# A cross-attention and mixture-of-experts kernel: the experts' stage rebuilt around its slots, with the last expert's second product done tile by tile

## The chip, the cores and the metric

The kernel runs on one core of one Trainium2 chip. The metric is the device time of one execution in microseconds (us), the median of several runs. A profile is one further execution, with its own time beside the span that it shows.

## What is computed

The reference has two layers. The first adds to x (8 batches of 256 tokens, 256 features) an mLSTM-like attention of the normed tokens over the context, with 8 heads, gates and a causal decay. The second is a mixture of 8 experts over all 2048 tokens:

```
logits = xf @ Wr + br
topv, topi = top_k(logits, 2);  gates = softmax(topv)
cap = N * 2 / 8 = 512           # slots of an expert, filled in order of tokens
xg  = xpad[buf]                 # the tokens in an expert's slots
h   = gelu(xg @ W1[e] + b1[e]); out = h @ W2[e] + b2[e]
final[token of slot] += out * gate of slot
x = x + final
```

W1 is 256 x 1024 and W2 1024 x 256 for each expert. All is float32.

## The kernel before

All engines' programs are written out by hand, each in its own block, with counting semaphores between them (`wait_ge` on one side, `then_inc` on the other). Nothing is scheduled by a tool: the order on each engine and in each queue is the order of the code.

**First stage** (up to about 190 us): the attention over 16 tiles of 128 tokens, and behind it, two tiles at a time, the norm, the router and the placing. GpSimd writes each token's row (256 normed features, its number, its first expert and its two gates) by an indirect DMA to one of 4096 slots in DRAM (tensor `slots`, 512 for each expert), line 432. The tokens after the attention go to the output tensor (lines 296 to 298), onto which the experts' results are then added. Expert 0's weights are loaded and split into a high part and a rest (`w_hi`, `w_lo`) in this stage.

**Experts' stage**, the one that the change touches, for e = 0 to 7:

- SP (SyncE's queue) loads, `load_expert(e)` (lines 300 to 313), the 512 slots of the expert into `xg[:, e % 2]` as four tiles of 128, and its bias b2 broadcast to all partitions into `b2_b`. For e >= 2 the load waits until the expert two back has been turned (`xg_turned`), its gates have been made (`weights_ready`) and its results have been scattered (`res_out`), since the scatter takes its row numbers from the same `xg`. Behind it in the queue stand the eight pieces of the next weights, 128x512 each (`load_piece`), into `w_raw`, each of which waits for the piece of the expert before to be split.
- TensorE turns the slots, `turn_slots(e)` (lines 1023 to 1036), with 8 transposes of 128x128 into `ps_x` (tile by tile, both halves of the features of each). For e >= 1 this stands after round 5 of the expert before.
- ScalarE makes `x_hi` of it (line 562, one instruction of 128x1024), VectorE the rest `x_lo` (line 790), both as fp32r, so that three products stand for one in float32.
- A round is one j of 8. `hidden(g)` (line 1054) does the first product for 128 of the 1024 hidden features and all 512 slots: 6 matmuls of 512 columns into one of two halves of `ps_s`. ScalarE applies Gelu (`g_f`, line 572) and makes `g_hi` (line 582), VectorE makes `g_lo` (line 830), each in one of three buffers. `output(g - 2)` (line 1071) does the second product two rounds later: for each of four tiles of slots 3 matmuls of 256 columns, summed over the eight rounds in four banks (`ps_a` twice, `ps_o`, `ps_f`). So all four tiles are finished in the last round of an expert.
- In each round ScalarE and VectorE also split one piece of the next expert's weights (`w_hi` line 578, `w_lo` line 823). The table for Gelu is loaded by a line of its own ahead of expert 0 (line 565).
- VectorE makes the gates of the slots (`slot_weights(e)`, lines 793 to 805) and the results (`results(e)`, line 814): res = product x gate + acc, a tile at a time, in round 1 of the expert behind.
- GpSimd (lines 442 to 468) gathers the present rows of the output by four indirect DMAs into `acc` (line 453) after the scatters of the expert before have landed, makes bias x gate (`bias_w`, line 459), waits for all four gathers, adds both (line 463), and scatters the four tiles of `res` (line 466) as they come. One `acc` and one `res` serve all experts.

## Time and profile before

| | us |
|---|---|
| median of 3 runs | 410.96 |
| lowest, highest | 410.91, 413.53 |
| the profiled execution's own time | 411.04 |
| its span | 409.3 |
| TensorE busy (matmuls) | 320.9 |
| VectorE, ScalarE, GpSimd busy | 238.1, 199.3, 229.2 |

The span is what the profile's clock shows from the first to the last instruction; the execution's own time is 1.74 us longer. The experts' stage is the part from about 190 us on. All row times are us from the start of the span. In rows PE is TensorE's matmuls and PEld its weight loads, DVE is VectorE, ACT ScalarE, POOL GpSimd, SPq the queue of DMAs that SyncE issues. A name such as `xg<-slots` is output and input. The granted clock is TensorE's, as a share of 2.4 GHz.

### The profile page before, as it was taken

What the parts mean: (1) busy time and instruction counts of PE and PEld (TensorE: products, weight loads), DVE (VectorE), ACT (ScalarE), POOL (GpSimd) and SP (SyncE); (2) the same over time, 40 slices, a digit from 0 to 9 for tenths busy, and PEclk for the clock granted to TensorE, in tenths of its full rate; (3) what the DMA queues carried; (4) which work ended last, traced back from release to release, by engine and by line L of the source; (5) the groups of instructions that cost most, each with busy time, mean ns of one, the idle gap of its engine ahead of it and who ended that gap; (6) DMA issues with size and microseconds to landing.
All of it is one profiled execution on the core that took longest, in us unless ns stands there. A gap on an engine that the chain in (4) does not pass through costs nothing.

```text
span 409.3 us, 6229 instructions
## 1 busy us (share of the span) xinstructions
PE 320.9 (78%) x2089; PEld 258.5 (63%) x2097; DVE 238.1 (58%) x632; ACT 199.3 (49%) x373; POOL 229.2 (56%) x273
## 2 busy tenths in 40 slices
PE   0798398898888953601799999999999999999940
PEld 0664264556465632501598989888888988989840
DVE  7641437789999997640365656465575646654220
ACT  1353366776647510110466665656555656664410
POOL 5260602443576658474660486665856668486680
PEclk9997579999999985555699999999999999999995
DMA  6920390000012111813432181552807236020100
GB/s 206 358 75 2 130 308 0 27 26 27 26 54 78 54 52 52 260 54 85 146 106 77 53 277 53 146 185 96 259 36 233 88 128 215 22 85 19 53 37 14
DMA packets 35256, 43.00 MB, mean 105 GB/s; under 512 B 4466, under 2 KB 28736, under 8 KB 35224
## 3 DMA queue, kind: packets, MB, share of 16 engines
q1 hardware_dynamic: 29656, 32.84, 25.3%
q0 software_dynamic: 4608, 9.53, 6.5%
q8 instruction: 17, 0.28, 0.3%
q10 hardware_dynamic: 960, 0.23, 0.3%
q14 instruction: 15, 0.12, 0.1%
HBM read 30.71 MB, written 14.81 MB: 111 GB/s over the span
## 4 chain that ended last, share of the span: by engine, by line
PE 41%; DMA 13%; issue 13%; POOL 10%; DVE 9%; ACT 9%; SPq 1%; POOLq 0%; DVEq 0%; ACTq 0%
PE ps_s L1054 14%; PE ps_a L1071 6%; DMA xg<-slots 6%; POOL out_dram L466 4%; DMA out_dram<-res,xg 4%; POOL slots L432 4%; ACT q_diag L492 4%; PE ps_f L1071 3%; PE ps_o L1071 3%; DMA x_all<-in_x_dram 3%; PE ps_x L1034 2%; DVE res L814 2%; PE ps_s L888 2%; PE ps_x L965 2%; DVE row L732 2%
## 5 line engine op out<-in xcount | busy, mean ns | idle before, releaser
L572 ACT ACTIVATE g_f<-ps_s,b_cols 128x512 f32<-128x512 f32 x64 | 44.1, 688 | 69.5 <-PE ps_s L1054 69.5
L823 DVE TENSOR_TENSOR w_lo<-w_raw,w_hi 128x512 fp32r<-128x512 f32 x56 | 41.4, 739 | 59.2 <-ACT w_hi L578 59.2
L466 POOL DMA_INDIRECT out_dram<-res,xg x32 | 34.2, 1068 | 43.2 <-DVE res L814 35.9
L830 DVE TENSOR_TENSOR g_lo<-g_f,g_hi 128x512 fp32r<-128x512 f32 x64 | 48.1, 752 | 12.3 <-ACT g_hi L582 10.2
L1054 PE MATMUL ps_s<-x_hi,w_hi 128*128 128x512 f32 x128 | 52.1, 407 | 2.5 <-DVE x_lo L790 2.5
L1054 PE MATMUL ps_s<-x_lo,w_hi 128*128 128x512 f32 x128 | 51.3, 401 | 0.0
L453 POOL DMA_INDIRECT acc<-out_dram,xg x32 | 34.2, 1068 | 30.5 <-DMA out_dram<-res,xg 16.1
L1054 PE MATMUL ps_s<-x_hi,w_lo 128*128 128x512 f32 x128 | 51.2, 400 | 0.0
L432 POOL DMA_INDIRECT slots<-row,slot_i x32 | 31.9, 998 | 21.3 <-DVE row L778 13.2
L582 ACT ACTIVATE g_hi<-g_f 128x512 fp32r<-128x512 f32 x64 | 39.8, 622 | 0.3
L1071 PE MATMUL ps_a<-w_lo,g_hi 128*128 128x256 f32 x128 | 36.2, 283 | 0.0
L459 POOL TENSOR_SCALAR bias_w<-b_b,gate_w 128x256 f32<-128x256 f32 x32 | 35.9, 1135 | 0.3
L1071 PE MATMUL ps_a<-w_hi,g_hi 128*128 128x256 f32 x128 | 36.1, 282 | 0.0
L1071 PE MATMUL ps_a<-w_hi,g_lo 128*128 128x256 f32 x128 | 36.0, 281 | 0.0
L578 ACT ACTIVATE w_hi<-w_raw 128x512 fp32r<-128x512 f32 x56 | 34.8, 621 | 0.0
L888 PE MATMUL ps_s<-q_diag,xcT 128*128 128x512 f32 x64 | 33.6, 650 | 0.3 <-ACT q_diag L492 0.3
L463 POOL TENSOR_TENSOR acc<-acc,bias_w 128x256 f32<-128x256 f32 x32 | 28.3, 914 | 2.9 <-DMA acc<-out_dram,xg 2.6
L677 DVE TENSOR_TENSOR cmat<-ps_s,decay 128x1024 f32<-128x1024 f32 x16 | 19.5, 1221 | 16.2 <-PE ps_s L888 11.9
L1054 PEld LDWEIGHTS ps_s<-x_hi,w_hi 128*128 128x128 f32 x128 | 24.8, 194 | 5.9 <-issue 2.9
L1054 PEld LDWEIGHTS ps_s<-x_lo,w_hi 128*128 128x128 f32 x128 | 24.6, 192 | 5.9
L528 ACT ACTIVATE decay<-ps_a 128x1024 f32<-128x1024 f32 x16 | 16.4, 1024 | 21.6 <-PE ps_a L941 21.4
L492 ACT ACTIVATE q_diag<-xcT 32x256 f32<-32x256 f32 x64 | 26.3, 410 | 1.2
(195 smaller groups left out, 762.2 us busy)
## 6 DMA issues: line engine op xcount, KB each, us to landing
w_raw<-in_L_ffn_W_dram SPq DMA_DIRECT2D x64, 256.0 KB, 6.0
slots<-pad_row SPq DMA_DIRECT2D x1, 4160.0 KB, 14.8
xg<-slots SPq DMA_DIRECT2D x7, 520.0 KB, 3.6
x_all<-in_x_dram SPq DMA_DIRECT2D x4, 512.0 KB, 9.8
c_all<-in_ctx_dram SPq DMA_DIRECT2D x4, 512.0 KB, 9.9
out_dram<-x_all SPq DMA_DIRECT2D x8, 256.0 KB, 2.1
b_b<-in_L_ffn_b_dram SPq DMA_DIRECT2D x8, 128.0 KB, 5.3
xg<-slots SPq DMA_DIRECT2D x4, 130.0 KB, 2.2
```

The costliest lines, as they stand in the source:

```text
L432: nc.gpsimd.indirect_dma_start(slots, bass.IndirectOffsetOnAxis(ap=slot_i[:, b % 2, c:c + 1], axis=0), row[:, b % ROWS, i, :], None, bound ...
L459: last = nc.gpsimd.tensor_scalar(bias_w[:, t, :], b2_b[:, e % 2, :], gate_w[:, e % 2, t:t + 1], None, ALU.mult)
L466: nc.gpsimd.indirect_dma_start(out_rows, bass.IndirectOffsetOnAxis(ap=xg[:, e % 2, t, TOKEN:TOKEN + 1].bitcast(U32), axis=0), res[:, t, :] ...
L492: last = nc.scalar.activation(q_diag[DH * j:DH * (j + 1), u % 2, :, j, :], xcT[DH * j:DH * (j + 1), u, 0:KC, :], ACT.Copy)
L572: nc.scalar.activation(g_f[:, g % 3, :], ps_s[:, (g % 2) * CAP:(g % 2 + 1) * CAP], ACT.Gelu, bias=b1_cols[:, g:g + 1]).then_inc(gelu_done, 1)
L578: nc.scalar.activation(w_hi[(e + 1) % 2][:, j, :], w_raw[:, j, :], ACT.Copy).then_inc(w_hi_ready, 1)
L582: nc.scalar.activation(g_hi[:, g % 3, :], g_f[:, g % 3, :], ACT.Copy).then_inc(g_hi_ready, 1)
L823: nc.vector.tensor_tensor(w_lo[(e + 1) % 2][:, j, :], w_raw[:, j, :], w_hi[(e + 1) % 2][:, j, :].bitcast(F32), ALU.subtract).then_inc(w_lo ...
L830: nc.vector.tensor_tensor(g_lo[:, g % 3, :], g_f[:, g % 3, :], g_hi[:, g % 3, :].bitcast(F32), ALU.subtract).then_inc(g_lo_ready, 1)
L888: last = mm(ps_s[:, k * 512:(k + 1) * 512], xcT[:, u, KC + k, :], q_diag[:, u % 2, k, :, :].rearrange("p j s -> p (j s)"), start=True, sto ...
L1054: last = mm(bank, a, b[:, s, k, :], start=(n == 0), stop=(n == 3 * KC - 1))
L1071: last = mm(out_bank(t), a[:, g % 3, cols], b, start=(j == 0 and n == 0), stop=(j == HJ - 1 and n == 2))
```

## The change

- `token` (3 buffers) takes a copy of the slots' token numbers, made by VectorE in `slot_weights`; gather and scatter take their rows from it. The load of an expert's slots no longer waits for `res_out`, and it stands ahead of the expert's eight weight pieces.
- All eight experts' b2 come in one broadcast load (`b2_b` has room for E) behind expert 1's slots.
- GpSimd makes `bias_w` first in each round, ahead of its wait for the scatters and ahead of the gather; the instruction now has two operations, mult and add of 0.0. Each of the four gathers has a semaphore of its own, and each tile's add waits for its own.
- The slots are turned half by half (all four tiles of features 0 to 127, then 128 to 255), and `x_hi`, `x_lo` and the waits of an expert's first product go by halves.
- `g_hi` and `g_lo` have eight buffers instead of three. In expert 7 the eight first products follow each other, and then `output_by_tile(t)` does the whole second product of one tile of slots after the other; VectorE's result of a tile waits for that tile alone.
- The written-out table load of Gelu is gone; the compiler's own stands ahead of the first Gelu.

```diff
             def load_expert(e):
                 if e >= 2:
-                    sp.wait_ge(xg_turned, e - 1)
+                    sp.wait_ge(xg_turned, KC * (e - 1))
                     sp.wait_ge(weights_ready, e - 1)
-                    sp.wait_ge(res_out, 16 * TT * (e - 1))
...
-                if e >= 2:
-                    sp.wait_ge(acc_ready, TT * (e - 1))
-                sp.dma_start(b2_b[:, e % 2, :], b2[e:e + 1, :].broadcast_to([P, D])).then_inc(b2_in[e % 2], 16)
...
             load_expert(1)
+            sp.dma_start(b2_b[:, :, :], b2.rearrange("(a e) d -> a e d", a=1).broadcast_to([P, E, D])).then_inc(b2_in, 16)
             for e in range(2, E):
+                load_expert(e)
                 for j in range(PIECES):
                     load_piece(e, j)
-                load_expert(e)
...
             for e in range(E):
...
+                pool.wait_ge(weights_ready, e + 1)
+                for t in range(TT):
+                    last = nc.gpsimd.tensor_scalar(bias_w[:, t, :], b2_b[:, e, :], gate_w[:, e % 2, t:t + 1], 0.0,
+                                                   ALU.mult, ALU.add)
+                link(last)
                 if e >= 1:
                     pool.wait_ge(res_out, 16 * TT * e)
                     pool.wait_ge(res_ready, TT * e)
...
-                pool.wait_ge(acc_in, 16 * TT * (e + 1))
-                for t in range(TT):
+                    pool.wait_ge(acc_in[t], 16 * (e + 1))
                     nc.gpsimd.tensor_tensor(acc[:, t, :], acc[:, t, :], bias_w[:, t, :], ALU.add).then_inc(acc_ready, 1)
...
             def x_high(e):
-                act.wait_ge(xg_turned, e + 1)
-                if e >= 2:
-                    act.wait_ge(ffn1_done, HJ * (e - 1))
-                nc.scalar.activation(x_hi[:, e % 2, :, :], ps_x[:, :].rearrange("p (k s) -> p k s", k=KC), ACT.Copy
-                                     ).then_inc(x_hi_ready, 1)
-
-            nc.scalar.preload_act_table_set("gelu_and_others")
+                for k in range(KC):
+                    act.wait_ge(xg_turned, KC * e + k + 1)
+                    if e >= 2:
+                        act.wait_ge(ffn1_done, HJ * (e - 1))
+                    nc.scalar.activation(x_hi[:, e % 2, k, :], ps_x[:, k * CAP:(k + 1) * CAP], ACT.Copy).then_inc(x_hi_ready, 1)
...
+                nc.vector.tensor_copy(token[:, e % 3, :], xg[:, s, :, TOKEN].bitcast(U32))
...
             def results(e):
                 for t in range(TT):
-                    if t == 0:
+                    if e == E - 1:
+                        dve.wait_ge(ffn2_done, HJ * e + t + 1)
+                    elif t == 0:
                         dve.wait_ge(ffn2_done, HJ * (e + 1))
...
+            def output_by_tile(t):
+
+                e, s = E - 1, (E - 1) % 2
+                pe.wait_ge(res_ready, TT * (e - 1) + t + 1)
+                for j in range(HJ):
+                    piece, at = PIECES // 2 + j // 2, (j % 2) * D
+                    hi, lo = w_hi[s][:, piece, at:at + D], w_lo[s][:, piece, at:at + D]
+                    if t == 0:
+                        pe.wait_ge(g_lo_ready, HJ * e + j + 1)
+                        pe.wait_ge(w_lo_ready, PIECES * e + piece + 1)
+                    for n, (a, b) in enumerate(((g_hi, hi), (g_hi, lo), (g_lo, hi))):
+                        last = mm(out_bank(t), a[:, j, t * P:(t + 1) * P], b, start=(j == 0 and n == 0),
+                                  stop=(j == HJ - 1 and n == 2))
+                last.then_inc(ffn2_done, 1)
...
-            for g in range(E * HJ + LAG):
-                if g < E * HJ:
-                    hidden(g)
-                if g >= LAG:
+            for g in range(E * HJ):
+                hidden(g)
+                if LAG <= g < (E - 1) * HJ + LAG:
                     output(g - LAG)
                 if g % HJ == 5 and g // HJ + 1 < E:
                     turn_slots(g // HJ + 1)
+            for t in range(TT):
+                output_by_tile(t)
```

How the change moves instructions. SP's queue, experts 1 to 3, before (`w_raw` is the weight pieces, `b_b` the broadcast bias):

```order
L310 DMA xg<-slots 128x4x260
L313 DMA b_b<-in_L_ffn_b_dram 128x256
L277 DMA w_raw<-in_L_ffn_W_dram 128x512 [waits w_lo_ready] x4
L281 DMA w_raw<-in_L_ffn_W_dram 128x2x256 [waits w_lo_ready] x4
L310 DMA xg<-slots 128x4x260 [waits res_out,weights_ready,xg_turned]
L313 DMA b_b<-in_L_ffn_b_dram 128x256 [waits acc_ready]
L277 DMA w_raw<-in_L_ffn_W_dram 128x512 [waits w_lo_ready] x4
```

And SP's queue at the same place after:

```order
L311 DMA xg<-slots 128x4x260
L319 DMA b_b<-in_L_ffn_b_dram 128x2048
L311 DMA xg<-slots 128x4x260 [waits weights_ready,xg_turned]
L279 DMA w_raw<-in_L_ffn_W_dram 128x512 [waits w_lo_ready] x4
L283 DMA w_raw<-in_L_ffn_W_dram 128x2x256 [waits w_lo_ready] x4
L311 DMA xg<-slots 128x4x260 [waits weights_ready,xg_turned]
L279 DMA w_raw<-in_L_ffn_W_dram 128x512 [waits w_lo_ready] x4
```

Expert 2's slots now stand ahead of its weight pieces and no longer wait for `res_out`; the small bias loads are one.

GpSimd from the scatters of one expert to those of the next, before (the DMA rows are the scatter, the gather, the scatter):

```order
L466 DMA out_dram<-res,xg 2048x256 [waits res_ready] x4
L453 DMA acc<-out_dram,xg 128x256 [waits res_out,res_ready,b2_in1,xg_in1]
L453 DMA acc<-out_dram,xg 128x256 x3
L459 TENSOR_SCALAR bias_w<-b_b,gate_w 128x256 [waits weights_ready]
L459 TENSOR_SCALAR bias_w<-b_b,gate_w 128x256 x3
L463 TENSOR_TENSOR acc<-acc,bias_w 128x256 [waits acc_in,pool_link]
L463 TENSOR_TENSOR acc<-acc,bias_w 128x256 x3
```

GpSimd, the same stretch after:

```order
L460 DMA out_dram<-res,token 2048x256 [waits res_ready] x4
L445 TENSOR_SCALAR bias_w<-b_b,gate_w 128x256 [waits weights_ready]
L445 TENSOR_SCALAR bias_w<-b_b,gate_w 128x256 x3
L452 DMA acc<-out_dram,token 128x256 [waits res_ready,res_out,pool_link]
L452 DMA acc<-out_dram,token 128x256 x3
L457 TENSOR_TENSOR acc<-acc,bias_w 128x256 [waits acc_in0]
L457 TENSOR_TENSOR acc<-acc,bias_w 128x256 [waits acc_in1]
L457 TENSOR_TENSOR acc<-acc,bias_w 128x256 [waits acc_in2]
L457 TENSOR_TENSOR acc<-acc,bias_w 128x256 [waits acc_in3]
```

The four biases went ahead of the gather, and with them its wait for `res_out`; the adds wait one by one.

TensorE at the end of the last expert, before: the last first product's end and the second product of one round, which goes through all four banks (`ps_a` twice, `ps_o`, `ps_f`):

```order
L1054 MATMUL ps_s<-x_lo,w_hi1 128x512
L1071 MATMUL ps_a<-w_hi1,g_hi 128x256 [waits g_lo_ready]
L1071 MATMUL ps_a<-w_lo1,g_hi 128x256
L1071 MATMUL ps_a<-w_hi1,g_lo 128x256
L1071 MATMUL ps_a<-w_hi1,g_hi 128x256
L1071 MATMUL ps_a<-w_lo1,g_hi 128x256
L1071 MATMUL ps_a<-w_hi1,g_lo 128x256
L1071 MATMUL ps_o<-w_hi1,g_hi 128x256
```

And after, TensorE at the end of the first products and the start of tile 0:

```order
L1051 MATMUL ps_s<-x_lo,w_hi1 128x512
L1051 MATMUL ps_s<-x_hi,w_hi1 128x512 [waits gelu_done]
L1051 MATMUL ps_s<-x_hi,w_lo1 128x512
L1051 MATMUL ps_s<-x_lo,w_hi1 128x512
L1051 MATMUL ps_s<-x_hi,w_hi1 128x512
L1051 MATMUL ps_s<-x_hi,w_lo1 128x512
L1051 MATMUL ps_s<-x_lo,w_hi1 128x512
L1082 MATMUL ps_a<-w_hi1,g_hi 128x256 [waits w_lo_ready,g_lo_ready,res_ready]
L1082 MATMUL ps_a<-w_lo1,g_hi 128x256
L1082 MATMUL ps_a<-w_hi1,g_lo 128x256
L1082 MATMUL ps_a<-w_hi1,g_hi 128x256 [waits w_lo_ready,g_lo_ready]
```

First products now stand behind first products, and the second product stays in one bank for all eight rounds before it goes to the next.

## Rows read from the trace of the kernel before

**Rows 1.** waits of TensorE from 130 to 410 us: waited for, us in total, times, longest
```profile
PE ps_x L1034 <- DMA xg<-slots: 21.3, 7, 16.2
```

**Rows 2.** windows: stretch, us, busy of PE, PEld, DVE, ACT, POOL, granted clock, DMA share, GB/s
```profile
226.50:362.00 135.50, 130.35 (x840) 117.60 (x839) 80.85 (x134) 81.14 (x137) 91.01 (x87) 1.00 0.44 142
```

**Rows 3.** chain that ended last, in order of time: start, us, what
```profile
231.96 2.67 DMA out_dram<-res,xg
234.70 3.59 DMA xg<-slots
238.34 1.09 PE ps_x L1034 x8
239.43 1.39 PE ps_s L1054 x6
...
242.25 1.40 PE ps_s L1054 x6
...
262.64 1.09 PE ps_x L1034 x8
...
393.27 0.88 DVE res L814 x2
```

**Rows 4.** timeline of all engines, 176 to 201 us: start, us, engine, instruction
```profile
176.28 1.28 ACT L565 ACT_TABLE_LOAD   x1
...
192.54 2.12 PE L1034 MATMUL ps_x<-ident,xg 128*128 128x128 f32 x8 [16.19 <-DMA xg<-slots]
...
193.97 0.29 PEld L1034 LDWEIGHTS ps_x<-ident,xg 128*128 128x128 f32 x2 [0.16 <-DMA xg<-slots]
194.70 1.02 ACT L562 ACTIVATE x_hi<-ps_x 128x1024 fp32r<-128x1024 f32 x1 [17.14 <-PE ps_x L1034]
195.83 1.22 DVE L790 TENSOR_TENSOR x_lo<-ps_x,x_hi 128x1024 fp32r<-128x1024 f32 x1 [14.63 <-ACT x_hi L562]
196.97 0.15 DVE L801 SCALAR_TENSOR_TENSOR gate_w<-xg 128x4 f32<-128x4 f32 x1
...
197.20 0.77 PE L1054 MATMUL ps_s<-x_hi,w_hi 128*128 128x512 f32 x1 [2.53 <-DVE x_lo L790]
...
200.14 0.69 ACT L572 ACTIVATE g_f<-ps_s,b_cols 128x512 f32<-128x512 f32 x1 [4.41 <-PE ps_s L1054]
```

**Rows 5.** windows at the start of the experts' stage
```profile
200.00:202.00 2.00, 2.00 (x6) 1.55 (x5) 0.62 (x2) 1.72 (x3) 1.69 (x2) 0.50 0.40 117
204.00:206.00 2.00, 2.00 (x16) 1.91 (x15) 1.68 (x3) 2.00 (x4) 2.00 (x3) 1.00 0.26 83
```

**Rows 6.** timeline of GpSimd (POOL), 226 to 400 us
```profile
227.93 1.09 POOL L466 DMA_INDIRECT out_dram<-res,xg  x1 [16.57 <-DVE res L814]
...
374.80 1.09 POOL L466 DMA_INDIRECT out_dram<-res,xg  x1 [2.90 <-DVE res L814]
...
378.77 0.97 POOL L466 DMA_INDIRECT out_dram<-res,xg  x1 [0.30 <-issue]
...
386.89 3.94 POOL L459 TENSOR_SCALAR bias_w<-b_b,gate_w 128x256 f32<-128x256 f32 x4
390.92 2.83 POOL L463 TENSOR_TENSOR acc<-acc,bias_w 128x256 f32<-128x256 f32 x4
394.58 1.09 POOL L466 DMA_INDIRECT out_dram<-res,xg  x1 [0.84 <-DVE res L814]
...
398.56 0.97 POOL L466 DMA_INDIRECT out_dram<-res,xg  x1 [0.30 <-issue]
```

**Rows 7.** groups by line and form: count, then busy us and mean ns, then idle before
```profile
L459 POOL TENSOR_SCALAR bias_w<-b_b,gate_w 128x256 f32<-128x256 f32 x32 | 35.9, 1135 | 0.3
...
L463 POOL TENSOR_TENSOR acc<-acc,bias_w 128x256 f32<-128x256 f32 x32 | 28.3, 914 | 2.9 <-DMA acc<-out_dram,xg 2.6
```

**Rows 8.** line L453, 381 to 396 us: ns min/median/max, first and last start; landings
```profile
L453 POOL DMA_INDIRECT acc<-out_dram,xg x4: 998/1006/1060, 381.9 to 385.8; - x4
...
DMA to landing us min/median/max: 2.8/2.8/4.0
```

More of the change, by code:

```diff
@@ L193, in build_program @@
         g_f = sb("g_f", [P, 3, CAP], F32)
-        g_hi = sb("g_hi", [P, 3, CAP], F32R)
-        g_lo = sb("g_lo", [P, 3, CAP], F32R)
+        g_hi = sb("g_hi", [P, HJ, CAP], F32R)
+        g_lo = sb("g_lo", [P, HJ, CAP], F32R)
         acc = sb("acc", [P, TT, D], F32)
@@ L198, in build_program @@
         res = sb("res", [P, TT, D], F32)
-        b2_b = sb("b2_b", [P, 2, D], F32)
+        b2_b = sb("b2_b", [P, E, D], F32)
+        token = sb("token", [P, 3, TT], U32)
         gate_w = sb("gate_w", [P, 2, TT], F32)
@@ L788, in x_low @@
             def x_low(e):
-                dve.wait_ge(x_hi_ready, e + 1)
-                nc.vector.tensor_tensor(x_lo[:, e % 2, :, :], ps_x[:, :].rearrange("p (k s) -> p k s", k=KC),
-                                        x_hi[:, e % 2, :, :].bitcast(F32), ALU.subtract).then_inc(x_lo_ready, 1)
+                for k in range(KC):
+                    dve.wait_ge(x_hi_ready, KC * e + k + 1)
+                    nc.vector.tensor_tensor(x_lo[:, e % 2, k, :], ps_x[:, k * CAP:(k + 1) * CAP],
+                                            x_hi[:, e % 2, k, :].bitcast(F32), ALU.subtract).then_inc(x_lo_ready, 1)
             def slot_weights(e):
@@ L827, in _ @@
                 dve.wait_ge(g_hi_ready, g + 1)
-                if g >= 3:
-                    dve.wait_ge(ffn2_done, g - 2)
-                nc.vector.tensor_tensor(g_lo[:, g % 3, :], g_f[:, g % 3, :], g_hi[:, g % 3, :].bitcast(F32), ALU.subtract
+                if g >= HJ:
+                    dve.wait_ge(ffn2_done, g - HJ + 1)
+                nc.vector.tensor_tensor(g_lo[:, g % HJ, :], g_f[:, g % 3, :], g_hi[:, g % HJ, :].bitcast(F32), ALU.subtract
                                         ).then_inc(g_lo_ready, 1)
@@ L1025, in turn_slots @@
                     pe.wait_ge(xg_in[e % 2], 16 * ((e + 1) // 2))
-                if e >= 1:
-                    pe.wait_ge(x_lo_ready, e)
+                    pe.wait_ge(x_lo_ready, KC * e)
                 else:
                     pe.wait_ge(placed, NBATCH)
-                for t in range(TT):
-                    if e == 0:
-                        pe.wait_ge(xg_first[t], 16)
-                    for k in range(KC):
+                for k in range(KC):
+                    for t in range(TT):
+                        if e == 0 and k == 0:
+                            pe.wait_ge(xg_first[t], 16)
                         last = nc.tensor.transpose(ps_x[:, k * CAP + t * P:k * CAP + (t + 1) * P],
                                                    xg[:, e % 2, t, k * P:(k + 1) * P], ident[:, :])
-                last.then_inc(xg_turned, 1)
+                    last.then_inc(xg_turned, 1)
             def hidden(g):
@@ L1070, in output @@
                     for n, (a, b) in enumerate(((g_hi, hi), (g_hi, lo), (g_lo, hi))):
-                        last = mm(out_bank(t), a[:, g % 3, cols], b, start=(j == 0 and n == 0), stop=(j == HJ - 1 and n == 2))
+                        last = mm(out_bank(t), a[:, g % HJ, cols], b, start=(j == 0 and n == 0), stop=(j == HJ - 1 and n == 2))
+                last.then_inc(ffn2_done, 1)
[11 more added lines that the diff above has]
+                                  stop=(j == HJ - 1 and n == 2))
                 last.then_inc(ffn2_done, 1)
@@ L1082, in _ @@
                     turn_slots(g // HJ + 1)
+            for t in range(TT):
+                output_by_tile(t)
 _INS = ["x", "ctx_1024", "L0_xattn_igate_w", "L0_xattn_igate_b", "L0_xattn_fgate_w", "L0_xattn_fgate_b",
```

35 lines of the change are left out of this document (14 added, 21 removed).

## The prediction

> **What bounds the kernel now.** I read the views from the coarse to the fine: first the waits of TensorE, then its busy time by stretch, then the chain that ended last, and last the timelines of the three places that it passes. TensorE's waits in the experts' stage name one releaser, the load of an expert's slots: 21.3 us in seven waits, the longest 16.2 us [rows 1]. That longest one lies before expert 0, where no product could run anyway; the other six make 21.3 - 16.2 = 5.1 us. Between expert 0's last rounds and expert 7 TensorE is busy 130.35 of 135.5 us [rows 2], and the missing 5.15 us are those six waits: nothing else stops it there. The chain shows one of them in order: the last scatter of an expert's results lands, only then is the load of the slots of the expert after next issued, 3.59 us later it has landed, and only then can TensorE turn it [rows 3]. From that turn to the next one it is 262.64 - 238.34 = 24.30 us [rows 3]; without the wait it would be eight rounds of 242.25 - 239.43 = 2.82 us and one turn of 1.09 us, 23.65 us.
>
> The chain leaves TensorE at two ends. At the start of the stage the turn, the two splits of the tokens and the first product stand one behind the other: turn 192.54, x_hi 194.70, x_lo 195.83, first product 197.20 [rows 4]. The clock granted to TensorE is 0.50 of full speed (1.2 GHz) then and still at 200 to 202 us, and 1.00 (2.4 GHz) from 204 us at the latest [rows 5]; before it TensorE had stood still for 16.2 us. At the end, all four tiles of expert 7 are finished together, the first result starts at 393.27 [rows 3], and four scatters follow: the first scatter starts at 394.58, the last at 398.56 [rows 6], and from there to the end of the span it is 409.3 - 398.56 = 10.7 us, which the change doesn't touch.
>
> **The slots' load.** The tokens' numbers are copied to a tile of their own, so the load no longer waits until the scatters have landed. What it still waits for (the turn and the gates of the expert two back) has happened about one expert earlier, and it is issued ahead of the eight weight pieces, not behind them. It thus runs more than a whole expert's 24 us ahead of the turn that needs it; even at twice 3.59 us [rows 3] it is early. What is late next? The weight pieces are released by the same w_lo as before, one every 2.82 us instead of in a burst behind the slots' load, so they come no later; the bias broadcasts vanish from SP's queue but for one of 1 MB before expert 2's slots, for which GpSimd now waits ahead of expert 0's gather; it stood idle 16.57 us before expert 0's first scatter [rows 6], which covers that. The next to be late could be GpSimd's round, so I work it out. In expert 6 to 7 it went from the first scatter at 374.80 to the end of the adds at 390.92 + 2.83 = 393.75, 18.95 us [rows 6]; with the slower adds and biases of the middle experts (914 and 1135 ns instead of 708 and 985 [rows 6, 7]) 0.8 + 0.6 us more, and with a gather that lands late some 1 us: about 21.4 us. The new order takes the landing wait of 381.9 - 379.7 = 2.1 us out [rows 6, 8] (the biases run in it) and puts the gather's landing in its place. That is under 23.65 us: the round stays hidden, and the six waits go whole. Term: **-5.1 us**.
>
> **The start.** The tokens go in two halves. TensorE turns half 0 of all four tiles first, the last tile being there at 193.97 [rows 4], so half 0 is turned at about 194.3; x_hi of a half costs half of its 1.02 us and 0.1 us of fixed cost, x_lo half of its 1.22 us and the same [rows 4] (estimates), and between the engines lies 0.1 us, as there: 194.35 + 0.61 + 0.1 + 0.71 + 0.13 = 195.9. The first product starts 197.20 - 195.9 = 1.3 us earlier. Half 1 is ready at about 196.5, before the three products of half 0 are through: the six of the first block took 200.14 - 197.20 = 2.9 us at the low clock, three take 1.5 us. If the clock rises as much earlier as the products start, the gain is 1.3 us; if it rises when it did, those 1.3 us are worked at half speed and the gain is 0.65 us; a rise at the very first product would give half of the 4.8 to 6.8 us that now pass at the low clock after 197.20 [rows 4, 5], so at least 2.4 us more. I take the first, as the rise followed the products' start: **-1.3 us**. In the later experts the halves lie under products: no cost. The eight copies of the token numbers on VectorE (some 0.15 us each, as its small operation at 196.97 [rows 4]) lie in its idle time.
>
> The table load of Gelu is no longer written out; it now falls between x_hi and the first Gelu. It took 1.28 us [rows 4]. ScalarE has from 195.5 to the end of the first product, 200.14 - 1.3 = 198.8, so 3.3 us are free and I cost it at nothing. The Trainium skill ("ScalarE: Activation LUTs", section "What ACT_TABLE_LOAD costs") puts a switch at 1.28 us for the load and some 1.38 us of drain on top; that would be 2.66 us, still under 3.3 us, but by the rule a first block at the high clock (1.4 us instead of 2.9) would leave 1.8 us, and 0.9 us would stand in the path; this trace shows no drain beside the load, which ran in an idle stretch.
>
> **The end.** The last expert's first products now run back to back (1.39 us each [rows 3]), then the second product tile by tile: 8 x (2.82 - 1.39) / 4 = 2.9 us a tile. ScalarE needs some 1.3 us for Gelu and g_hi (0.69 [rows 4], and 0.61 as for the half of x_hi), just under 1.39 us, so TensorE ends when it did, just before 393.27 [rows 3], and by its own schedule has tile 0 done 3 x 2.9 = 8.7 us earlier. Tile 0's last three products wait for g_lo of the last block, some 2.1 us after it (0.69 + 0.61 + 0.7 and the gaps), when TensorE gets there after 7 x 0.36 = 2.5 us: a stall of a few tenths at most, and not in the path as the next lines show. That suggests that three of the four scatters could leave early. But tile 0 also needs its accumulator, and here GpSimd's order decides. Its last scatter of expert 6 ends at 378.77 + 0.97 = 379.74 [rows 6]. Then come the four biases, now ahead of the gather (their gates have been there since expert 6's sixth round, so their wait costs nothing): 4 x 1.135 = 4.54 us by the group's mean [rows 7], to 384.3. The four gathers start at 384.4, the last at 388.35, done at 389.35 (pitch as in [rows 6, 8]). They land 2.8 us after their start, one of them 4.0 [rows 8], so the last is in at 391.15. The adds: 2.83 us for four [rows 6], 389.4 to 392.2. Only then comes the first scatter, at 392.25 instead of 394.58, and the last one 3.98 us later at 396.2: 2.3 us earlier. The result of tile 3 (393.7) is in time for it. Term: **-2.3 us**. Bounds: were GpSimd free, only tile 3's result would decide, 393.8 instead of 398.56, -4.7 us; if the last gather takes 4.0 us and the adds the 914 ns of the group's mean, -1.2 us.
>
> Of the bias there is one unknown: it now has a second operation, mult and then add of 0.0. No GpSimd instruction of two operations on 256 elements is in the trace. Its nearest rows are the one-operation form, 1135 ns, and the add of two tiles, 914 ns [rows 7]; I take 1135 and keep 0.7 to 1.6 us. I also take the mean, not the 985 ns of the last expert (386.89, 3.94 us for four [rows 6]), since VectorE's g_lo now come twice as densely over them. That is the Trainium skill's rule too ("SBUF — State Buffer", section "Who interferes with whom"): a VectorE instruction with two SBUF inputs contends with a GpSimd instruction that reads SBUF. By the rule absent the end term would be 2.9 us, not 2.3; the trace agrees as far as it goes, adds and biases being quicker in the last expert, where VectorE is idle.
>
> **Sum.** 1.3 + 5.1 + 2.3 = 8.7 us off the profiled execution's own 411.04 us: 402.3 us (span 400.6). The median of the runs is 410.96 us, as good as the same base.
>
> **Rivals.**
> 1. *The bias on GpSimd becomes the bound: slower than before.* A round of GpSimd is 5.0 us of scatters, 4 biases, 5.0 us of gathers [rows 6, 8] and some 4.6 us of landing and adds at 914 ns, 14.6 + 4b. From expert 0's first scatter, 227.93 [rows 6] and so 226.6 after the start's gain, seven rounds and 3.98 + 10.7 us make the end. It passes 409.3 us when a round is 24.0 us, so b over 2.35 us, twice today's. At 2.6 us a bias: 226.6 + 7 x 25.0 + 14.7 = 416.3, 418 us. For it: the form isn't in the trace, and this engine's biases with one tile to read are dearer than its adds with two. Against it: nothing says that an added 0.0 doubles it. 4%.
> 2. *Another wait takes the place of the slots' load* (weights, or half splits at the turn): 411.04 - 1.3 - 2.3 = 407.4 us. For: the turn is tight. Against: no other wait of TensorE stands in rows 1 and 2, and GpSimd's round has 2 us of room. 8%.
> 3. *The end gives nothing*: the accumulator of expert 7 comes as late as before, by a slow gather or back-to-back products that wait for Gelu (0.1 us of room each): 404.6 us. 12%.
> 4. *The end gives all*, gather and adds faster than I read: 411.04 - 1.3 - 5.1 - 4.7 = 399.9 us. 10%.
> The forecast keeps 66%; the clock's rise moves it by 0.65 us up or some 2.4 us down.
>
> **The numbers.** Low: 411.04 - 2.0 - 5.1 - 3.9 = 400.0 us. High: to reach into rival 3 with the clock's smaller gain and a little of rival 2, 405.5 us. One per cent is 4.1 us and about what a measurement of this kernel tells from no change: faster by more than that needs under 406.9 us, forecast and rivals 3 and 4, 88%; rival 2 is within it, 8%; rival 1 is slower, 4%.
>
> **What would show it.** Right: in the profile of the changed kernel TensorE's waits for the slots' load past expert 0 are gone and turns are 23.6 to 23.8 us apart; the first product starts 3.3 to 3.5 us after the first turn (before 4.66 us); in the last expert the results of tiles 0 to 2 are written ahead of TensorE's end, each released by GpSimd's add, not by TensorE. Wrong: biases over 1.6 us; turns still over 24 us apart with another releaser; the last scatter's start less than 1 us or more than 4 us closer to TensorE's end; a Gelu that waits for the table.

## The result and the profile after

| | before | after |
|---|---|---|
| median of 4 runs, us | 411.05 (410.91 to 413.53) | 401.5 (400.03 to 402.41) |
| ratio of the times | | 0.9748, 95% interval 0.9717 to 0.978 |
| the profiled execution's own time, its span | 411.04, 409.3 | 400.03, 398.3 |

The change is 2.5% faster, by 9.6 us in the medians and by 11.0 us between the two profiled executions. The forecast was 402.3 us.

The places after, in the order of the prediction. Waits of TensorE from 130 us on, of the experts' stage alone, answering to [rows 1]:

```profile
PE ps_x L1030 <- DMA xg<-slots: 17.0, 2, 16.4
...
PE ps_s L1051 <- DVE x_lo L784: 0.7, 1, 0.7
```

Both of the waits for the slots' load lie before expert 0 (16.4 us, and 0.6 us for its second pair of tiles). The six later ones are gone, and from expert 0's last rounds into expert 7 TensorE never stands still, as against [rows 2]:

```profile
217.00:362.00 145.00, 145.00 (x942) 132.05 (x941) 90.70 (x159) 92.08 (x161) 90.81 (x96) 1.00 0.41 127
```

The timeline of TensorE at a turn after, and at one of before with a wait:

```profile
235.49 0.28 PE L1068 MATMUL ps_f<-w_hi,g_lo 128*128 128x256 f32 x1
235.61 1.03 PE L1030 MATMUL ps_x<-ident,xg 128*128 128x128 f32 x8
236.40 0.48 PE L1051 MATMUL ps_s<-x_hi,w_hi 128*128 128x512 f32 x1
```

```profile
237.16 0.29 PE L1071 MATMUL ps_f<-w_hi,g_lo 128*128 128x256 f32 x1
238.34 1.09 PE L1034 MATMUL ps_x<-ident,xg 128*128 128x128 f32 x8 [0.89 <-DMA xg<-slots]
239.18 0.48 PE L1054 MATMUL ps_s<-x_hi,w_hi 128*128 128x512 f32 x1
```

From the last product ahead of the turn to the first one behind it it is 0.91 us after and 2.02 us before: 1.11 us for a wait shown as 0.89. The undisturbed turn starts 0.12 us behind the matmul before it (235.61 against 235.49), though that one's record is 0.28 us long. After a wait this overlap is lost (0.17 us), and the turn takes 0.84 us to the next product instead of 0.79. So this wait costs what the view shows plus 0.22 us. The turns now stand 23.47 us apart (23.46 to 23.47 in all six intervals); before it was 24.54 us in the mean (24.30 to 24.69).

The start of the stage, in the timeline of all engines, answering to [rows 4], and the clock in windows, answering to [rows 5]:

```profile
191.50 0.73 PE L1030 MATMUL ps_x<-ident,xg 128*128 128x128 f32 x2 [16.39 <-DMA xg<-slots]
192.80 1.68 PE L1030 MATMUL ps_x<-ident,xg 128*128 128x128 f32 x6 [0.57 <-DMA xg<-slots]
193.66 0.60 ACT L557 ACTIVATE x_hi<-ps_x 128x512 fp32r<-128x512 f32 x1 [18.64 <-PE ps_x L1030]
...
195.13 1.28 ACT L565 ACT_TABLE_LOAD   x1
195.20 0.76 PE L1051 MATMUL ps_s<-x_hi,w_hi 128*128 128x512 f32 x1 [0.72 <-DVE x_lo L784]
...
198.13 0.69 ACT L565 ACTIVATE g_f<-ps_s,b_cols 128x512 f32<-128x512 f32 x1 [1.72 <-PE ps_s L1051]
```

```profile
200.00:202.00 2.00, 2.00 (x7) 1.58 (x6) 0.93 (x3) 1.30 (x3) 1.58 (x2) 0.66 0.33 112
202.00:204.00 2.00, 2.00 (x16) 1.88 (x15) 1.52 (x3) 1.96 (x4) 0.00 (x0) 1.00 0.22 64
```

And the end, in the timelines of GpSimd and VectorE, answering to [rows 6]:

```profile
370.55 0.97 POOL L460 DMA_INDIRECT out_dram<-res,token  x1 [0.30 <-issue]
371.55 3.10 POOL L445 TENSOR_SCALAR bias_w<-b_b,gate_w 128x256 f32<-128x256 f32 x4
375.48 1.23 POOL L452 DMA_INDIRECT acc<-out_dram,token  x1 [0.83 <-POOL bias_w L445]
...
379.63 1.00 POOL L452 DMA_INDIRECT acc<-out_dram,token  x1 [0.30 <-issue]
380.66 2.82 POOL L457 TENSOR_TENSOR acc<-acc,bias_w 128x256 f32<-128x256 f32 x4
383.64 1.03 POOL L460 DMA_INDIRECT out_dram<-res,token  x1 [0.17 <-issue]
...
387.55 0.97 POOL L460 DMA_INDIRECT out_dram<-res,token  x1 [0.30 <-issue]
```

```profile
381.54 0.48 DVE L811 SCALAR_TENSOR_TENSOR res<-ps_a,gate_w,acc 128x256 f32<-128x256 f32 x1 [5.78 <-POOL acc L457]
382.19 0.48 DVE L811 SCALAR_TENSOR_TENSOR res<-ps_a,gate_w,acc 128x256 f32<-128x256 f32 x1 [0.17 <-POOL acc L457]
382.88 0.48 DVE L811 SCALAR_TENSOR_TENSOR res<-ps_o,gate_w,acc 128x256 f32<-128x256 f32 x1 [0.20 <-POOL acc L457]
385.20 0.48 DVE L811 SCALAR_TENSOR_TENSOR res<-ps_f,gate_w,acc 128x256 f32<-128x256 f32 x1 [1.84 <-PE ps_f L1082]
```

TensorE ends at 385.17. GpSimd's chain from expert 6's last scatter (end 371.52) decides, and the last scatter starts 2.38 us behind TensorE's end instead of 5.33. The biases, grouped, answering to [rows 7]:

```profile
L445 POOL TENSOR_SCALAR bias_w<-b_b,gate_w 128x256 f32<-128x256 f32 x32 | 23.0, 739 | 10.2 <-DMA b_b<-in_L_ffn_b_dram 10.0
```

The 10.0 us of waiting for the 1 MB bias load lie ahead of expert 0's gather, where nothing waits for GpSimd.

**A ruler for all runs.** Two things move from one execution to the next under any edit, by more than most parts of this change are worth: when the first stage is through (expert 0's slots' load issued at 189.17 to 193.26 us), and when the clock rises after the first product (2.7 to 6.1 us). So each profile is cut at the same points. Columns: issue of that load; from it to the first product of the stage; from there to the first product at 2.4 GHz; from the first product to TensorE's end; the same less half of the low-clock time (the middle, as if the clock had been high at once); TensorE's waits for slots past expert 0; and from TensorE's end to the last scatter. From the last scatter to the span's end it is 10.7 to 10.8 us in all of them.

| profile | issue | to product | to 2.4 GHz | to end | middle | waits | end to last scatter |
|---|---|---|---|---|---|---|---|
| before | 190.43 | 6.77 | 5.26 | 196.03 | 193.4 | 5.1 | 5.33 |
| after | 189.17 | 6.03 | 6.11 | 189.97 | 186.9 | 0 | 2.38 |
| e1_load_waits_again | 190.21 | 6.00 | 4.82 | 199.14 | 196.7 | 7.0 | 2.84 |
| e2_bias_behind_gather | 191.76 | 6.07 | 5.60 | 189.66 | 186.9 | 0 | 2.25 |
| e3_last_round_by_round | 190.59 | 6.54 | 3.11 | 188.57 | 187.0 | 0 | 5.27 |
| e4_bias_ahead_of_scatter | 191.50 | 5.74 | 5.68 | 189.94 | 187.1 | 0 | 1.32 |
| e5_changed_again | 191.06 | 5.92 | 3.56 | 188.92 | 187.1 | 0 | 2.55 |
| e6_bias_one_operation | 193.26 | 6.44 | 4.82 | 189.40 | 187.0 | 0 | 4.20 |
| e7_whole_splits | 190.95 | 8.23 | 3.12 | 190.40 | 188.8 | 0 | 2.41 |
| e8_table_load_early | 191.21 | 5.62 | 3.98 | 189.17 | 187.2 | 0 | 2.45 |
| e9_load_place_alone | 190.51 | 5.55 | 3.98 | 189.06 | 187.1 | 0 | 2.38 |
| e10_before_with_two_operations | 190.06 | 7.04 | 4.40 | 196.44 | 194.2 | 5.9 | 5.30 |
| e11_bias_ahead_again | 190.06 | 5.84 | 2.69 | 188.80 | 187.5 | 0 | 2.07 |
| e12_changed_third | 191.53 | 5.93 | 5.69 | 189.76 | 186.9 | 0 | 2.38 |

The first two rows give the 11.0 us of the profiles: 1.26 in the first stage (not repeated: the other profiles of the changed kernel, e5 and e12, issue that load at 191.06 and 191.53), 0.74 to the first product, 6.06 to TensorE's end, 2.95 behind it.

### The profile page after: what moved, and what is told of

The parts are those of the page before. It is cut to its first block and busy times, and to the rows that moved or that the text cites. A ratio compares the mean times of both kernels' runs of the same rounds, so it can differ in the third digit from the quotient of the medians.

```text
span 398.3 us, 6241 instructions
## 1 busy us (share of the span) xinstructions
PE 320.8 (81%) x2097; PEld 258.3 (65%) x2097; DVE 242.1 (61%) x648; ACT 200.0 (50%) x381; POOL 217.5 (55%) x273
## 5 line engine op out<-in xcount | busy, mean ns | idle before, releaser
L820 DVE TENSOR_TENSOR w_lo<-w_raw,w_hi 128x512 fp32r<-128x512 f32 x56 | 44.9, 802 | 62.4 <-ACT w_hi L571 62.4
L460 POOL DMA_INDIRECT out_dram<-res,token x32 | 34.0, 1062 | 50.3 <-DVE res L811 42.8
L452 POOL DMA_INDIRECT acc<-out_dram,token x32 | 37.2, 1161 | 16.3 <-issue 10.4
L431 POOL DMA_INDIRECT slots<-row,slot_i x32 | 31.9, 998 | 21.3 <-DVE row L771 13.4
L1068 PE MATMUL ps_a<-w_lo,g_hi 128*128 128x256 f32 x112 | 31.6, 283 | 0.0
L1068 PE MATMUL ps_a<-w_hi,g_hi 128*128 128x256 f32 x112 | 31.6, 282 | 0.0
L1068 PE MATMUL ps_a<-w_hi,g_lo 128*128 128x256 f32 x112 | 31.6, 282 | 0.0
L445 POOL TENSOR_SCALAR bias_w<-b_b,gate_w 128x256 f32<-128x256 f32 x32 | 23.0, 739 | 10.2 <-DMA b_b<-in_L_ffn_b_dram 10.0
L457 POOL TENSOR_TENSOR acc<-acc,bias_w 128x256 f32<-128x256 f32 x32 | 26.7, 864 | 2.3 <-DMA acc<-out_dram,token 2.0
L522 ACT ACTIVATE decay<-ps_a 128x1024 f32<-128x1024 f32 x16 | 16.4, 1024 | 21.7 <-PE ps_a L938 21.5
L1051 PEld LDWEIGHTS ps_s<-x_hi,w_lo 128*128 128x128 f32 x128 | 24.7, 193 | 3.4
```

The costliest lines, as they stand in the source:

```text
L431: nc.gpsimd.indirect_dma_start(slots, bass.IndirectOffsetOnAxis(ap=slot_i[:, b % 2, c:c + 1], axis=0), row[:, b % ROWS, i, :], None, bound ...
L445: last = nc.gpsimd.tensor_scalar(bias_w[:, t, :], b2_b[:, e, :], gate_w[:, e % 2, t:t + 1], 0.0, ALU.mult, ALU.add)
L452: nc.gpsimd.indirect_dma_start(acc[:, t, :], None, out_rows, bass.IndirectOffsetOnAxis(ap=token[:, e % 3, t:t + 1], axis=0), bounds_check= ...
L460: nc.gpsimd.indirect_dma_start(out_rows, bass.IndirectOffsetOnAxis(ap=token[:, e % 3, t:t + 1], axis=0), res[:, t, :], None, bounds_check= ...
L820: nc.vector.tensor_tensor(w_lo[(e + 1) % 2][:, j, :], w_raw[:, j, :], w_hi[(e + 1) % 2][:, j, :].bitcast(F32), ALU.subtract).then_inc(w_lo ...
L1051: last = mm(bank, a, b[:, s, k, :], start=(n == 0), stop=(n == 3 * KC - 1))
```

## The experiments

Ratios are against the kernel before, measured beside the run: its median was 412.27 us beside e1 to e4, 412.55 beside e5 to e8, and 411.39 beside e9 to e12. So ratios compare better than medians across these groups. Unless said, an edit is made to the changed kernel.

**e1_load_waits_again.** The load with its old wait and its old place.

```diff
                     sp.wait_ge(weights_ready, e - 1)
+                    sp.wait_ge(res_out, 16 * TT * (e - 1))
...
-                load_expert(e)
                 for j in range(PIECES):
                     load_piece(e, j)
+                load_expert(e)
```

> The changed kernel with the slots' load put back: behind the eight weight pieces and waiting for res_out. My theory (the load's wait cost TensorE 5.1 us in six waits, and its first transposes after a wait run slower, 1.09 instead of 0.87 us a turn, 1.3 us more): turns about 24.5 us apart instead of 23.5, waits of TensorE for xg of 0.7 to 0.9 us each, time 401.5 + 6 = 407.5 us. Rival (the gain came from other parts, the load only lay in the chain beside a tight GpSimd round): within 1.5 us of 401.5.

Measured: 409.29 us, ratio 0.9917 (0.9892 to 0.9943); against the changed kernel's 401.4 us 7.9 us are lost, more than expected. The profiled execution is the longest of the nine (410.64 us), so what follows holds for it, and somewhat less for the median. The waits are back, and they are longer than before, 7.0 us in six instead of 5.1: the loads landed 3.6 to 4.6 us after their issue, in the kernel before 3.6 to 3.7. Why they took longer is not shown. The longest, in the timeline of TensorE, and the clock around it:

```profile
238.10 1.50 PE L1031 MATMUL ps_x<-ident,xg 128*128 128x128 f32 x8 [1.89 <-DMA xg<-slots]
```

```profile
236.00:238.00 2.00, 0.21 (x2) 0.01 (x1) 1.29 (x2) 0.56 (x2) 1.69 (x2) 1.00 1.02 334
238.00:240.00 2.00, 1.90 (x10) 1.80 (x11) 0.58 (x1) 0.96 (x2) 1.39 (x3) 0.66 1.03 384
240.00:242.00 2.00, 2.00 (x7) 1.52 (x6) 1.19 (x6) 0.23 (x1) 1.21 (x2) 0.50 1.01 364
242.00:244.00 2.00, 2.00 (x16) 1.92 (x15) 0.57 (x1) 1.73 (x3) 1.66 (x3) 0.99 0.04 12
```

TensorE stood still for 1.89 us, began again at 238.10, and by the shares of these windows the clock was at 1.2 GHz from about 238.6 to 242.0 us. The other five, up to 1.53 us, and the six of before, up to 1.0 us, left the clock at 1.00. The six intervals are 9.8 us longer than 6 x 23.47: 7.0 us of waits, 6 x 0.22 of what a wait costs beyond its idle time, and 1.5 left for the low clock. The 1.3 us that the expectation added for slower transposes is right in size, but its reading is not: the turn's record is 1.09 us behind a wait and 1.03 without one, not 0.87, and most of the loss is the overlap. So the load is the main part of the change, and in this execution one wait 0.9 us longer than the longest of before cost the clock too.

**e9_load_place_alone.** Is it the wait or the place? The second hunk of e1's edit alone.

> The changed kernel, but each expert's slots' load stands behind its eight weight pieces again, as before the change; it still doesn't wait for the scatters. In the run where the load had both its old place and its old wait, TensorE's clock fell to 1.2 GHz behind one wait of 1.89 us, which accounts for what its six waits left over. Theory: the wait for the scatters is all of it and the place is worth nothing: no wait of TensorE for the slots, turns 23.47 us apart, 187.1 us from the first product to TensorE's end less half of the low-clock time, 400 to 402.5 us. Rival: the load behind the pieces lands late in the weights' stream and stops TensorE in some experts: waits for the slots of 1 us or more, over 403 us.

Measured: 400.13 us, ratio 0.9713 (0.967 to 0.9755); no wait for slots, middle 187.1. The place is worth nothing: from behind the pieces the load of expert 2's slots goes out at 219.82 us, 15.8 us ahead of its turn. All of the load's gain is the wait for the scatters.

**e3_last_round_by_round.** Expert 7's second product as before: `output(g - LAG)` in every round, no `output_by_tile`.

> The changed kernel with the last expert's second product round by round as before, results of all four tiles at its end. Theory: first scatter 1.3 us after TensorE's end, last one 4.0 us later, so 5.3 us from TensorE's end to the last scatter's start instead of 2.4: time 401.5 + 2.9 = 404.4. Rival (tile by tile gives nothing, the two-operation bias does): 401.5 to 402.

Measured: 404.88 us, ratio 0.9828 (0.9783 to 0.9873), near the 404.4 expected. The last scatter is 5.27 us behind TensorE's end, as before. The results and the first scatter:

```profile
385.74 0.88 DVE L809 SCALAR_TENSOR_TENSOR res<-ps_a,gate_w,acc 128x256 f32<-128x256 f32 x2 [2.03 <-PE ps_f L1066]
```

```profile
387.05 1.03 POOL L460 DMA_INDIRECT out_dram<-res,token  x1 [2.75 <-DVE res L809]
```

The accumulators were there at 384.3; all four results waited for TensorE. So without the tile order the end gains nothing, and a quicker GpSimd alone wins nothing there.

**e2_bias_behind_gather.** The four biases behind the four gathers, as before the change.

> The changed kernel with the four biases put back behind the gather, still of two operations. Theory (GpSimd's chain sets the end of the changed kernel; there the order bias 3.1 + gap 0.8 + gather 5.2 + adds 2.8 = 11.9 us becomes landing 2.1 + gather 5.2 + bias 2.9 + adds 2.8 = 13.0 us): last scatter starts about 1.1 us later against TensorE's end, time 402.6. Rival (TensorE sets the end): no change, 401.5; TensorE's waits unchanged in both.

Measured: 401.02 us, ratio 0.9712 (0.9652 to 0.9771); the end is 2.25 us, where it should have been a good microsecond longer. The timeline of GpSimd says why:

```profile
379.84 1.00 POOL L448 DMA_INDIRECT acc<-out_dram,token  x1 [0.30 <-issue]
380.88 1.85 POOL L452 TENSOR_SCALAR bias_w<-b_b,gate_w 128x256 f32<-128x256 f32 x4
```

Behind the gathers VectorE is idle, and four biases take 1.85 us instead of 3.10. Ahead of the gathers they cover the scatters' landing (1.95 us here from the last scatter's end to the first gather), but cost 3.10 us and a gap of 0.83 us. The one order is worth the other: 11.9 us from scatter to scatter here, 12.1 after. The expectation took the duration to stay, and fell. What no run takes apart is the semaphore of each gather. In the profile after, the adds began at 380.66, and the last gather, started at 379.63, landed between 2.7 and 3.3 us later, the range of all four. One wait for all four, as before, would have held the adds until 382.3 to 382.9, so an estimated 1.7 to 2.3 us of the end hang on the four semaphores.

**e6_bias_one_operation.** The bias multiplies alone.

```diff
-                                                   ... 0.0, ALU.mult, ALU.add)
+                                                   ... None, ALU.mult)
```

> The changed kernel with the bias as one operation again. Theory (the second operation made it quicker, 739 ns instead of 1135): biases of 1.0 to 1.1 us, 4.0 to 4.4 us for four in the last expert instead of 3.1, all in the end's chain: 0.9 to 1.3 us slower, 402.4 to 402.8. Rival (the order, not the form, made them quicker, since they now run while the DMA stands idle): mean stays at 0.74, no change of time.

Measured: 402.3 us, ratio 0.976 (0.9731 to 0.9789); the end is 4.20 us, 1.8 more, where 0.9 to 1.3 were expected. The group, and expert 7's four:

```profile
L445 POOL TENSOR_SCALAR bias_w<-b_b,gate_w 128x256 f32<-128x256 f32 x32 | 34.4, 1096 | 9.7 <-DMA b_b<-in_L_ffn_b_dram 9.5
```

```profile
375.48 5.00 POOL L445 TENSOR_SCALAR bias_w<-b_b,gate_w 128x256 f32<-128x256 f32 x4
```

In the same place the form with one operation takes 1096 ns and the form with two 739. The part of the edit that looked like pure cost is a gain of 1.8 us at the end of the profile. In the medians it is 0.9 us against e5, with intervals that overlap, so the size rests on the profiles.

**e10_before_with_two_operations.** The same from the other side: the kernel before, with `0.0, ALU.mult, ALU.add` in its bias and nothing else.

> The kernel before with one edit: the bias on GpSimd multiplies and adds 0.0 instead of multiplying alone. Theory (the form is what makes it quicker, and in the kernel before nothing waits for GpSimd): a bias takes 0.7 to 0.8 us instead of 1.135, the results still wait for TensorE, and the time is that of the kernel before within 1 us. Rival A (the biases were quicker by their new place in the round): still 1.1 us each. Rival B (GpSimd's round sets when the scatters land, and so part of the slots' load's wait): TensorE's six waits shrink by 1 us or more, and the time with them.

Measured: 411.9 us, ratio 1.001 (0.9988 to 1.0031).

```profile
L459 POOL TENSOR_SCALAR bias_w<-b_b,gate_w 128x256 f32<-128x256 f32 x32 | 16.9, 543 | 0.3
```

The bias takes 543 ns instead of the 1135 of [rows 7], less than the 0.7 to 0.8 us expected, and nobody notices: the last scatter is 5.30 us behind TensorE's end. Rival A is out: the form makes it quicker, though why it does is not shown. Rival B is out too: the waits grew by 0.8 us, they didn't shrink.

**e7_whole_splits.** `x_hi` and `x_lo` in one instruction each, as before; the slots are still turned by halves, so this undoes only a part.

> The changed kernel with x_hi and x_lo in one instruction each (the transposes' order and the rest stay). Theory: first product starts 0.7 to 1.3 us later after the slots' load, the rest unchanged: 402.2 to 402.8. Rival (the slots' arrival sets it): within 0.3 us.

Measured: 403.89 us, ratio 0.9795 (0.9763 to 0.9828), slower than expected. At the start it has 8.23 us to the first product. Of these 3.95 lie behind the landing of the second pair of tiles (195.23, itself 0.65 us later after the issue than in the profile after), where the changed kernel needs 2.40. Nothing in the expectations foresaw that the middle would be 1.8 us longer. The groups of `g_lo` in e7 and after, and in e7 one of them with what GpSimd did beside it:

```profile
L826 DVE TENSOR_TENSOR g_lo<-g_f,g_hi 128x512 fp32r<-128x512 f32 x64 | 61.0, 954 | 3.8 <-ACT g_hi L575 3.7
```

```profile
L827 DVE TENSOR_TENSOR g_lo<-g_f,g_hi 128x512 fp32r<-128x512 f32 x64 | 47.9, 749 | 3.9 <-ACT g_hi L575 3.9
```

```profile
242.70 3.75 DVE L826 TENSOR_TENSOR g_lo<-g_f,g_hi 128x512 fp32r<-128x512 f32 x1
```

```profile
243.09 2.82 POOL L457 TENSOR_TENSOR acc<-acc,bias_w 128x256 f32<-128x256 f32 x4
```

An instruction of 0.68 us took 3.75: it ended 0.54 us behind GpSimd's four adds (242.70 + 3.75 = 246.45 against 243.09 + 2.82 = 245.91), while the adds ran at their quickest, 0.70 us each. The same pair stands at 290.06, 337.44 and 361.35 (3.76, 3.77, 3.75 us), each with a burst of adds of 2.8 us started 0.4 us later. TensorE then waits for that `g_lo`, 0.7 us in four waits. Three of the four lie in an interval between two turns, and these three intervals are 23.89, 23.89 and 23.92 us long instead of 23.47. So such a meeting costs about 0.43 us, and four of them make 1.7 of the 1.8 us. In the changed kernel the adds fall on a `w_lo`, at 359.48 one of 2.13 us, and nobody waits for it; in e3 such a `w_lo` of 2.12 us stands four times, and the middle is 187.0. The Trainium skill ("SBUF — State Buffer", section "Who interferes with whom") calls the pair of ports that VectorE and GpSimd share an exclusive lock, and has a VectorE instruction with two SBUF inputs contend for it with a GpSimd instruction that reads SBUF. The trace agrees, with 2.82 us of adds inside one `g_lo`. By the same section the order of issue decides who blocks; here the record of `g_lo` starts 0.39 us ahead of the adds, and yet it is `g_lo` that is held, so that part is not borne out. What moves this meeting of the two in e7 onto a `g_lo` is only argued: the whole split of 1.23 us puts VectorE's rounds later.

**e8_table_load_early.** Gelu's table load written out ahead of `x_high(0)` again, one line.

> The changed kernel with the Gelu table loaded by hand again, ahead of x_hi. Theory (1.28 us inside 1.7 to 3.3 us of idle time of ScalarE): no change, within 0.3 us. Rival (the load's drain delays the first Gelu): up to 0.9 us faster.

Measured: 401.43 us, ratio 0.9736 (0.9708 to 0.9765): no difference from the 401.42 us of e5. With the load out of the way at 177.07 the first Gelu still waits for its product:

```profile
199.76 0.69 ACT L566 ACTIVATE g_f<-ps_s,b_cols 128x512 f32<-128x512 f32 x1 [3.02 <-PE ps_s L1052]
```

**e5_changed_again.** The changed kernel itself.

> The changed kernel once more, as the base for the small edits of this call. The four runs so far lie in two pairs, 400.0 and 400.6, 402.4 and 402.4. Theory: the pairs come from the first loads (the profile's fast run had the first stage 1.25 us shorter than before's, all of it before 45 us) and from the clock's rise; a median of 401 to 402. Rival: they come from the experts' stage; then a second profile shows another length between the first product and TensorE's end than 190.0 us.

Measured: 401.42 us, ratio 0.9735 (0.9707 to 0.9763). Middle and end are those of the profile after to 0.2 us, while the first stage is 1.9 us later and the clock rises 2.5 us earlier. From the first product to TensorE's end it is 188.92 us and not 190.0, the sign that the rival named; but the earlier rise is worth half of 2.5 us, and the middle is the same. So the theory holds.

**e4_bias_ahead_of_scatter.** The next expert's biases between an expert's adds and its scatters, where GpSimd waits for TensorE anyway.

```diff
                     nc.gpsimd.tensor_tensor(acc[:, t, :], acc[:, t, :], bias_w[:, t, :], ALU.add).then_inc(acc_ready, 1)
+                if e + 1 < E:
+                    pool.wait_ge(acc_ready, TT * (e + 1))
+                    biases(e + 1)
```

> The changed kernel with the biases of the next expert made between an expert's adds and its scatters, where GpSimd stands idle 5.5 us. Theory (bias and the 0.8 us gap behind it stand in the last chain, the gather could start when the scatters have landed, 2.1 us after their end instead of 3.9): last scatter 1.8 us earlier, then almost released by tile 3's result: 399.7. Rival (TensorE or the landing is the bound already): 401.5. Rival 2 (the biases now delay the scatters in the middle): over 401.5.

Measured: 401.32 us, ratio 0.9754 (0.9699 to 0.9808). The theory's 399.7 us did not come. The end is 1.32 us, 1.1 us less than in the profile after and not 1.8, and its last step in the timelines is no longer GpSimd's:

```profile
387.21 0.48 DVE L818 SCALAR_TENSOR_TENSOR res<-ps_f,gate_w,acc 128x256 f32<-128x256 f32 x1 [2.39 <-PE ps_f L1089]
```

```profile
388.50 0.97 POOL L467 DMA_INDIRECT out_dram<-res,token  x1 [1.03 <-DVE res L818]
```

That is the floor of this end: TensorE's last product, one result, one scatter.

**e11_bias_ahead_again** and **e12_changed_third**, measured beside each other.

> The changed kernel with the next expert's biases between an expert's adds and its scatters, as in e4_bias_ahead_of_scatter, with more rounds. Theory: what it takes off the end is real but small, 2.5 - 1.3 = 1.1 us between TensorE's end and the last scatter, as the bound there is then TensorE's own end; since the first stage and the clock's rise scatter by more than that, the medians differ by 0 to 2 us from the changed kernel's in the same call. Rival: the biases ahead of the scatters hold up the middle or the start of the end in some runs, and it isn't faster at all: last scatter 2 us or more behind TensorE's end.

> The changed kernel once more, beside e11_bias_ahead_again: 401.4 us (400.5 to 402.4), last scatter 2.4 to 2.6 us behind TensorE's end, 187.1 us from the first product to TensorE's end less half of the low-clock time; first stage (issue of expert 0's slots' load at 189 to 193 us) and the clock's rise (3.1 to 6.1 us after the first product) elsewhere than in the two profiles before.

Measured: e11 400.08 us, ratio 0.9721 (0.9691 to 0.9752); e12 401.66 us, ratio 0.9749 (0.9724 to 0.9774). The end of e11 is 2.07 us, not 1.3, by one gather that landed 4.8 us after its start instead of 2.7 to 2.8:

```profile
381.96 0.74 POOL L461 TENSOR_TENSOR acc<-acc,bias_w 128x256 f32<-128x256 f32 x1 [1.76 <-DMA acc<-out_dram,token]
```

By the sign that its rival named, 2 us or more, e11's profile went to the rival, though it was the gather and not a held scatter that did it. So the move wins 0.3 and 1.1 us at the end in two profiles. The ratio of e4 is no lower than the changed kernel's 0.9748, and e11's median is 1.6 us under e12's, with intervals of the ratios that overlap. It is a likely small gain, not a proven one.

## Why the prediction was right, and where its steps were off

The time, the direction and the mechanism of the three terms held; the sizes of all three were off, and the choice on the clock was not borne out. The load (-6.4 for -5.1) and the end (-2.95 for -2.3) gave more, the start less (-0.9 for -1.3): 1.6 us more than forecast in all. That the first median, 401.5, lies only 0.8 us under the forecast's 402.3 is partly luck of the runs; the three pairs of medians of the two kernels differ by 9.6, 11.1 and 9.7 us, the forecast by 8.7.

- **The slots' load, -5.1 predicted.** The waits went whole, and nothing took their place, as predicted; rival 2 did not come. The term was mis-sized: the six intervals shortened by 147.23 - 6 x 23.47 = 6.4 us. The step at fault is to price six waits at the idle time shown, 21.3 - 16.2 = 5.1 us; each costs 0.22 us more, together 1.3. The unhindered turn interval of 23.65 us seemed to confirm the 5.1, but it was built from the 1.09 us that the turn's record is long, where to the next product it is 0.79 us. Against the "23.6 to 23.8 us apart" of the prediction the turns are 23.47 apart. e1 and e9 show that the wait alone does it.
- **The start, -1.3 predicted.** 0.74 us in the profiled pair; over the eleven profiles with halves the way from the issue to the first product is 5.55 to 6.54 us against 6.77 and 7.04 without, so about 0.9 in the mean of 5.97. The splits went as worked out: from x_hi's start to the first product it is 195.20 - 193.66 = 1.54 us (1.55 predicted). The step at fault is "half 0 is turned at about 194.3", 0.3 us after the last tile's landing. By halves TensorE stands still until the second pair of tiles is there (0.57 us), and then has two transposes of half 0 to do, 0.86 us to x_hi where some 0.35 were reckoned. So the first product came 3.70 us after the first turn, not 3.3 to 3.5.
- **The clock.** The choice was that its rise follows the products. It doesn't keep a distance: 2.7 to 6.1 us behind the first product in the eleven profiles with halves, 5.26 and 4.40 in the two without. The changed kernel itself has 6.11, 3.56 and 5.69. In the profiled pair it took back 0.43 us. No edit is seen to set it, and what does stays open.
- **The end, -2.3 predicted.** 2.95 us. Two steps were mis-sized and one was missing. The four biases took 3.10 us, not 4.54. Between the last bias and the first gather stand 0.83 us that the sum didn't have, and the gathers took 0.2 us more. The adds took the 2.8 us expected. From expert 6's last scatter to the last scatter this makes 16.0 us for 16.5; the rest of the difference is TensorE, which ended 13.65 us behind expert 6's last scatter instead of 13.49. The results of tiles 0 to 2 were released by GpSimd's add and the last one by TensorE, as predicted. e3 shows that without the tile order there is no term, and e6 that 1.8 us of it hang on the form of the bias.
- **The bias with two operations.** The forecast kept 0.7 to 1.6 us and took 1135 ns; it is 739 ns in its place, near the low end, and 543 in the old place. Rival 1, that it would become the bound, has its ground gone: a second operation makes this instruction quicker. That it is dearer under dense `g_lo`, as the Trainium skill's rule in the prediction had it, is shown by e2: 1.85 us for four with VectorE idle, 3.10 under `g_lo`.
- **The table load, nothing predicted.** 1.28 us behind x_hi, ended at 196.41, and the first Gelu waits until 198.13 for its product; e8 agrees. A drain of 1.38 us as in the Trainium skill's rule would have ended at 197.79, ahead of the Gelu, so the trace doesn't decide on the drain.
- **Rivals 3 and 4.** The end gave neither nothing nor all. Its floor (4.7 us if GpSimd were free) was shown by e4 at 4.0 us.

The three terms as measured, 6.4 + 0.9 + 2.95 = 10.3 us, meet the ratios of the three measurements of the changed kernel (0.9735 to 0.9749 of 411 to 412.5 us: 10.3 to 10.9 us).

## What to carry to other kernels

Price a wait from the starts of the instructions around it, not from their records' lengths: pipelined work hides part of its length, and the loss is more than the idle time shown. When an edit changes an instruction's form, measure the form in its place; here the longer expression was the quicker one, and worth 1.8 us at the end of the profiles, more than the split of the start. Where effects of one or two microseconds are in question, cut every profile at the same events, since a first stage and a clock that move by chance hide them in the medians.

## What the hardware showed that was not expected

- GpSimd's `tensor_scalar` on 128x256 float32 with a scalar per partition: mult alone 1135 and 1096 ns, mult and add of 0.0 543 and 739 ns; 0.46 us with VectorE idle (e2: four in 1.85 us). Why two operations are quicker than one is not shown.
- A burst of four GpSimd adds held one VectorE instruction with two SBUF inputs for its whole length: 3.75 us instead of 0.68 (e7).
- Behind a wait of TensorE of 1.89 us the clock stood at 1.2 GHz from about 238.6 to 242.0 us; behind waits of up to 1.53 us it stayed at 2.4 GHz (e1). The Trainium skill ("TensorE: Matmul & The Clock Gate", section "HAM oscillation — how this bites in real kernels") has waits for DMAs between groups of matmuls, of some 3 to 5 us in its example, bring the low clock back; here a single one of 1.89 us did.
- A gather behind a wait on GpSimd's own last instruction starts 0.83 us after it ended; between gathers it is 0.30 us.
